# Moving the parts of the routing of a unit to other row steps in the second mixer

## The edit

The twelve parts of a unit are no longer tied to the row step of the same number. Parts 0 to 3 stay at steps 0 to 3 (only part 0 has work on DVE), parts 4 to 7 go to steps 6 to 9, step 10 has none, and parts 8 to 11 go to steps 11 to 14. The exponential on ACT goes with part 5. The rank product on PE goes from step 7 to step 10, the product that reuses its bank waits for the same reader as before at its new place, and the row scatter on POOL starts at step 47 and not 44. No instruction is added, taken away or changed.

```diff
-        ROUTE_LAG, SCATTER_LAG = 32, 44
+        ROUTE_LAG, SCATTER_LAG = 32, 47
+        PART_AT = {n: n for n in range(4)} | {n + 2: n for n in range(4, 8)} | {n + 3: n for n in range(8, 12)}
+        RANKS_AT, RANKS_READ_AT = 10, 11
...
+        def route_part(r):
+            u, n = unit(r, ROUTE_LAG)
+            return (u, PART_AT[n]) if n in PART_AT else (None, None)
...
-                u, n = unit(r, ROUTE_LAG)
+                u, n = route_part(r)
                 if n == 5:
                     act.wait_ge(rt["dist"], G + u + 1)
...
-                u, _ = unit(Q * c + 5 - 8, ROUTE_LAG)
+                u, _ = unit(Q * c + 5 - RANKS_READ_AT - 1, ROUTE_LAG)
...
                 u, n = unit(r, ROUTE_LAG)
-                if n == 7:
+                if n == RANKS_AT:
                     pe.wait_ge(rt["chosen"], G + u + 1)
...
-                u, part_of = unit(r, ROUTE_LAG)
+                u, part_of = route_part(r)
```

## What the kernel has to compute

```python
x = x + _L0_conv_ref(_ln_c(x), ...)
t = _to_tokens(x)
t = t + _L0_ffn_ref(_ln_t(t), ...)
x = _from_tokens(t, x)
x = x + _L1_conv_ref(_ln_c(x), ...)            # second mixer
t = _to_tokens(x)
t = t + _L1_ffn_ref(_ln_t(t), ...)             # its routing is done inside the second mixer
...
scores = jnp.einsum('bsd,de->bse', x, gate_w) + gate_b
probs = jax.nn.softmax(scores, axis=-1)
topk_vals, topk_idx = jax.lax.top_k(probs, TOP_K)
mask = jnp.sum(jax.nn.one_hot(topk_idx, NUM_EXPERTS, dtype=probs.dtype), axis=-2)
masked = probs * mask
masked = masked / (jnp.sum(masked, axis=-1, keepdims=True) + 1e-09)
```

## The kernel as it stood

| | |
|---|---|
| time, median of 3 runs | 2073.93 us (2054.46, 2073.93, 2075.59) |
| time of the profiled execution | 2059.39 us |
| its span | 2057.5 us |
| mean granted clock of TensorE | 0.904 of full speed |
| PE busy | 1790.0 us (87%) |
| DVE busy | 1592.3 us (77%) |
| POOL busy | 1252.2 us (61%) |
| ACT busy | 1102.7 us (54%) |

### One profiled run, no edit

How to read it: one execution, slowest core, us unless ns; L and a number is a source line. 1 busy time by engine, 2 the same in 40 slices (tenths; PEclk the granted TensorE clock), 3 DMA queues, 4 the chain that set the end, 5 groups by cost and what they waited for, 6 DMA issues and landing times. The chain is left out here.

```text
span 2057.5 us, 63539 instructions
## 1 busy us (share of the span) xinstructions
PE 1790.0 (87%) x24986; PEld 1396.8 (68%) x24986; DVE 1592.3 (77%) x5061; ACT 1102.7 (54%) x2139; POOL 1252.2 (61%) x1313
## 2 busy tenths in 40 slices
PE   4875855898999949999999999999999959999996
PEld 3663743676777747777777777777777646777775
DVE  6686646886777856888989898989888769777775
ACT  2441320666777746555555545555453236777774
POOL 3248344587578754445465665667565657787776
PEclk9676665899999979999999999999999659999998
DMA  9320002366655663000000000000000025666564
GB/s 144 101 78 32 16 20 92 98 193 195 206 185 177 187 137 48 4 3 4 3 11 10 11 11 11 10 12 11 8 12 11 12 93 168 191 189 197 183 190 125
DMA packets 95404, 174.18 MB, mean 85 GB/s; under 512 B 53256, under 2 KB 66550, under 8 KB 95108
## 3 DMA queue, kind: packets, MB, share of 16 engines
q10 hardware_dynamic: 21312, 102.00, 15.5%
q1 hardware_dynamic: 56516, 41.86, 8.7%
q0 software_dynamic: 17280, 26.26, 3.7%
HBM read 134.71 MB, written 36.72 MB: 83 GB/s over the span
## 5 line engine op out<-in xcount | busy, mean ns | idle before, releaser
L1185 PE MATMUL ps<-rounded 97*128 97x512 f32 (+4 forms) x952 | 390.2, 410 | 24.5 <-DMA rounded<-weights_by_expert 10.1
L1186 PE MATMUL ps<-rounded 97*128 97x512 f32 (+4 forms) x952 | 371.3, 390 | 0.0
L1187 PE MATMUL ps<-rounded 97*128 97x512 f32 (+4 forms) x952 | 371.2, 390 | 0.0
L960 ACT ACTIVATE rounded<-ps 128x512 fp32r<-128x512 f32 (+1 forms) x444 | 259.6, 585 | 200.4 <-PE ps L1187 116.4
L2132 DVE TENSOR_TENSOR rounded<-arena,rounded 128x512 fp32r<-128x512 f32 (+1 forms) x321 | 248.1, 775 | 132.7 <-ACT arena L961 98.1
L1276 PE MATMUL ps<-rounded 128*128 128x464 f32 (+2 forms) x1428 | 316.2, 357 | 0.4 <-ACT rounded L980 0.4
L1276 PEld LDWEIGHTS ps<-rounded 128*128 128x128 f32 x1428 | 236.9, 197 | 49.1 <-issue 2.9
L961 ACT ACTIVATE arena<-ps 128x512 f32<-128x512 f32 (+1 forms) x444 | 260.1, 586 | 0.0
L779 POOL TENSOR_TENSOR w<-arena,consts 128x384 f32<-128x384 f32 x128 | 107.1, 837 | 240.9 <-issue 228.7
L1185 PEld LDWEIGHTS ps<-rounded 97*128 97x128 f32 (+2 forms) x952 | 168.5, 177 | 83.3 <-issue 17.6
L711 POOL TENSOR_TENSOR rounded<-arena,rounded 128x512 fp32r<-128x512 f32 (+1 forms) x123 | 154.9, 1259 | 92.7 <-ACT arena L961 87.9
(11 more groups left out here) (365 smaller groups left out, 3880.9 us busy)
## 6 DMA issues: line engine op xcount, KB each, us to landing
rounded<-weights_by_expert ACTq DMA_DIRECT2D x148, 673.0 KB
arena<-rows SPq DMA_DIRECT2D x68, 208.0 KB
residual<-in_x SPq DMA_DIRECT2D x16, 384.0 KB, 7.3
weights_by_expert<-rounded SPq DMA_DIRECT2D x8, 672.0 KB, 3.6
residual<-after_ffn SPq DMA_DIRECT2D x12, 384.0 KB, 7.1
w<-in_w SPq DMA_DIRECT2D x4, 576.0 KB
rows<-arena SPq DMA_DIRECT2D x11, 208.0 KB
after_ffn<-arena POOLq DMA_INDIRECT x142
```

The source lines that it names most:

```text
L960: act.activation(hidr[:, 0, c, 0:width(t)], bank(UPS[step % len(UPS)])[:, 0:width(t)], ACT.Gelu)
L1185: pe.matmul(dst, left[0], right[0], start=start, stop=False)
L1186: pe.matmul(dst, left[1], right[0], start=False, stop=False)
L1187: return pe.matmul(dst, left[0], right[1], start=False, stop=stop)
```

## Timing with the edit

The kernel now needs 0.59% more time.

The changed kernel takes 2078.87 us in the median of 42 runs, the kernel before 2064.0 us in 42 runs beside them. The ratio of the two is 1.0059, 95% interval 1.0041 to 1.0077: slower by 0.6%, some 12 us. The profiled execution of the changed kernel took 2079.62 us, its span is 2077.8 us and its mean granted clock 0.896, against 2059.39 us, 2057.5 us and 0.904. Every ratio here leaves out executions over 1.5% above the fastest of the same kernel, which are in a second, slower state, so it isn't quite the ratio of the medians beside it.

A forecast was written before the change was run, and what follows sets the result against it. PE was taken to set the pace in the second mixer. 12 us from gate waits plus 4 or 5 from clock drops made about 16 us off the median, 2058 us, stated as 2057 us, range 2034 to 2080.

The forecast's parts named there:

- the wait at step 6 goes: Unit step 6: steps 4 and 5 get no parts, so PE's gate wait there, 2.3 us on average, should go.
- small operations on DVE and large products on POOL exclude each other: Part 5's small tensor_tensors end only with POOL's product, 1.47 and 1.49 us against 0.2; about 3.5 us per step.
- the sum: Second mixer: 12 us from shorter gate waits plus 4 or 5 us from fewer clock drops, about 16 us off.
- The gate's term: PE's gate waits in six units: of about 4.6 us per unit some 2.6 are left, 12 us saved.
- the wait at step 10 shrinks to 0.6 us because part 7 has only four operations: Unit step 10: with part 7's four operations at step 9, PE's wait shrinks to perhaps 0.6 us.
- the price of a hold: Full steps and ends of parts 6 and 9: every operation held for 1.5 us in the strongest opposing case.
- The forecast's strongest rival: Holds make waits at steps 10 and 14 grow to 4 us; about 2095 us; slower by over 1% had 0.10.
- a new wait of about 2 us at step 14: Unit step 14: a new PE wait of about 2 us arises behind parts 9 and 10.
- the clock: After PE's gate waits the clock drops to 0.71 over 5 us; halving six 1.5 us losses saves 4 or 5.

## Afterwards

### Why the prediction was wrong

It forecast 2057 us, faster than the 2073.93 us of three runs by some 16 us. Over 42 runs the kernel before stands at 2064.0 us and the changed one at 2078.87 us, ratio 1.0059 (1.0041 to 1.0077). The direction was wrong.

In what follows a unit is 16 image rows whose routing DVE does in twelve parts, spread over 16 row steps. The mask product is the DVE product of every row that PE's products of that row wait for; the gate is the DVE product of every fourth row (steps 2, 6, 10 and 14 of a unit) that PE's transposes wait for.

**The main cause.** The forecast gain didn't come because the change moved routing work on DVE without moving it out of POOL's way. An operation of 16 columns that takes 0.17 us alone is held until POOL's products are through, up to 2.93 us behind three of them in a row. Before, the held operations were in steps 5 and 9 of a unit (in one unit in step 4 too); after, they are in steps 8, 9, 12 and 13, with shorter ones in 6 and 7. Over units 0 to 5 DVE spends 110.0 us on the moved parts before and 104.7 us after, and PE waits 34.6 us before and 35.1 us after in these 96 steps. With nothing more than the second halves of parts 6 and 9 taken from the end of their step to its top, these parts took DVE 87.2 us and PE's waits fell to 20.4 us; the kernel took 2046.36 us, ratio 0.9894 (0.9808 to 0.998). So the place of these halves costs the changed kernel more than all of its loss. How much more is known roughly: 1.6% by the ratios (1.0059 less 0.9894), at least 0.6% by the ends of the intervals, and 17.1 us or 0.8% by the mixer's stretch in the pair of traces. With DVE's order left alone and POOL's two large products a row step later, PE's waits fell to 17.6 us and the ratio was 0.9948 (0.9921 to 0.9974). That the time didn't fall is thereby shown; why it rose by 12 us is shown for 2.8 us only (see the end of the mixer, and what is left open).

**Right: the wait at step 6 goes.** It was 2.2 to 2.5 us in five of six units for the gate; after the change no wait for the gate is left there.

**Right: small operations on DVE and large products on POOL exclude each other.** It had been read off the ends of two rows. With DVE untouched and POOL's two large products a row step later, the held operation went from 2.93 to 1.47 us and still ended with a POOL product; that kernel took 2066.66 us beside 2077.22 us for the kernel before. The Trainium skill, SBUF — State Buffer, section "Who interferes with whom", states this as a rule: an instruction of DVE with two inputs in SBUF contends with a GpSimd instruction that reads SBUF, and tensor_reduce never does. The trace agrees: tensor_tensors on 16 columns took 1.47 and 2.93 us beside POOL's products and 0.17 us without them, while the reduction of part 10 began in the middle of a POOL product (1266.54 us, the product from 1265.81 to 1267.31) and took 0.30 us. Beside POOL's operation on 48 columns no hold is seen: the tensor_tensor that started with it at 1265.42 us took 0.16 us.

**Wrong, the step that failed: of PE's waits the sum counted those for the gate alone, and put the wait for the mask at nothing.** The gate's term came out nearly as forecast: over six units these waits fell from 23.0 to 12.2 us, 10.8 us less, where 12 us had been forecast. But the waits for the mask grew from 3.8 to 12.9 us, and PE's small gaps in which it waits for nothing that the profile shows from 4.2 to 7.5 us, so that all waits together stayed as they were. The new mask waits are 1.1 us at step 9 in two units and 1.0 us at step 13 in four, with one of 0.3 us 6.5 us in all; most of the rest is at steps 1, 10 and 14. The forecast held the end of steps 8 and 12 for harmless. But POOL begins its products there, and the second half of part 6, three small operations, took 3.58 us in three of the units, the one operation of part 9 2.93 us in five. Both stand at the end of a step with r % 4 = 0, ahead of the mask product of the next step, in which no gate falls due: PE waits for the mask there and for the gate one step later. Before, the hold at the end of a step (1.5 us in step 5) was followed by the step with the gate, and one wait covered both.

**Half right: the wait at step 10 shrinks to 0.6 us because part 7 has only four operations.** It is 2.0 us for the gate in two of the units and none in the other four, 0.7 us on average. The reason given isn't what decides: in these two units the hold in step 8 had put DVE back, and part 7's second half was itself held 1.4 us in step 9.

**Wrong: the price of a hold.** The forecast's strongest rival had the holds at the ends of these steps, but each for one product, 1.5 us, and made both waits at steps 10 and 14 grow to 4 us and the time 2095 us. The holds were longer and the waits shorter (2.0, and 1.6 to 2.4 us). What counts is how many POOL instructions stand in a row, and the trace before had it: an operation of part 9 took 2.43 us there over POOL's 0.52, 0.83 and 1.49 us.

**Right: a new wait of about 2 us at step 14.** It is 1.6 to 2.4 us in units 1 to 4, with the 1.0 us for the mask at step 13 on top; units 0 and 5 have none for the gate there.

**Missing from the sum: the end of the mixer.** The last unit that is routed inside the mixer now has parts 8 to 11 in the row steps behind the last output sum, where DVE alone sets the pace. From that sum to the last unit's part 0 it is 5.43 us against 2.64 us. With this unit alone back at its old steps it was 2.63 us, and the kernel took 2070.02 us, ratio 1.0035 (0.9998 to 1.0071).

**Wrong: the clock.** The sum took 4 or 5 us from fewer drops of the clock. The gaps stayed, and so did the drops: 0.71 over 5 us behind the gap at step 14, 0.71 before behind the one at step 6. Over the whole mixer the granted clock was 0.960 before and 0.957 after, and over the whole program 0.8991 in the mean of 19 executions of the kernel before and 0.8948 in that of 44 of the changed one. An estimate from these means: the mean time (2063.2 and 2078.5 us), times one less the clock, is 208.2 us before and 218.7 us after. If PE set the pace throughout, that would be 10.5 us; it doesn't, so it is less.

**What is left open.** In the pair of traces 4.8 us of the loss lie between the first and the last exponential and 2.8 us in the hand-over to the last stage; the ratio says 8 to 16 us. The 2.8 us came back with the one edit that aims at them. The 4.8 us are no larger than the spread of that stretch between two executions of one kernel (859.3 and 865.6 us), and they are not idle time of PE (37.1 us before, 37.2 us after) but PE busy for longer over the same work (816.0 and 820.7 us), which goes with the lower clock. The later row scatter alone gave 1.0031 (0.9994 to 1.0068) and 1.0019 (0.9992 to 1.0046), so it may hold 0 to 0.4% of it; its two traces have the mixer's clock at 0.945 and 0.949. Parts 8 to 11 moved alone, without 4 to 7, gave 1.013 (1.0063 to 1.0198), with waits of 37.6 us, only 3 us above before, and a mean clock of 0.8925 against 0.8991. How the 12 us divide isn't settled, nor what lowers the clock where the waits are the same.

### What to carry to other kernels

When work is moved between row steps to relieve an engine, the count of operations in the new step is the wrong price: look at what the other engines do at that moment, at the order inside the step, and at every wait of the critical engine and not only at the one to be removed. Small VectorE operations belong where GpSimd is idle, and behind, not ahead of, the operation that the critical engine waits for. The last iteration of a software pipeline is to be priced by itself, since work that hides in the steady state is bare in its tail.

### What the runs showed of the hardware that was not expected

A held DVE operation can miss its turn at several changes from one POOL instruction to the next: it was held 2.93 us over POOL's 0.52, 0.84 and 1.50 us, and 1.47 us over 0.53 and 0.84 us when the third was gone. This isn't so each time. In unit 0 of the changed kernel the same operation was let in after one POOL instruction, though the next followed at once (DVE, then POOL):

```profile
1042.39 0.81 DVE L1651 TENSOR_TENSOR w<-w 128x16 f32<-128x16 f32 x1
```

```profile
1042.09 1.07 POOL L785 TENSOR_TENSOR w<-arena,consts 128x384 f32<-128x384 f32 x1
1043.13 1.52 POOL L791 TENSOR_TENSOR arena<-arena 128x768 f32<-128x768 f32 x1
```

The long holds ended where POOL went over to an instruction on 48 or on 4 columns. What decides it, no run shows.

The conversion of 16 columns to integers (line 1660, one input) was held too, 1.48 us to the end of a POOL product. The Trainium skill, SBUF — State Buffer, section "Who interferes with whom", counts copy and cast among the operations that can take the shared ports when their operands meet certain conditions, and this row agrees.

Whether a hold occurs at all depends on when POOL comes: the second half of part 6, at the same place in the stream, took 3.58 us in three units and 0.38 us in another. In the last it was through at 1233.83 us, and POOL's products began at 1235.75 us.
